# Split rows and fp32r projections in layer 1's attention, normalization in groups of four tiles, routing by eight maxima, in a four-layer transformer kernel on Trainium2

### Which function is being tuned?

```python
for layer in range(4):
    xn = layernorm(x)                       # 2048 x 256
    x = x + attention[layer](xn) + ffn[layer](xn)
```

```python
q, k, v = xn @ Wq, xn @ Wk, xn @ Wv         # 16, 4, 4 heads of 128; the gate is k
y = softmax(causal(rot(q) @ rot(k).T / sqrt(128))) @ v
gl = log_sigmoid(k) / 16                    # decay of the linear attention's state
S = S * exp(gl_t) + softmax(k_t) v_t ;  o_t = softmax(q_t) @ S
out = (0.5 * y + 0.5 * o) @ Wo
```

### What was edited?

Normalization. The 16 tiles go in four groups of four: DVE takes the statistics of group g and then scales group g - 1, while ACT has the root of g - 1. Four PSUM banks instead of two tiles, each for a pair of token tiles; ACT copies a pair at a time. The addition of n2f is done on POOL in four pieces. ACT takes a dummy root first. A normalization can issue loads, split weights and give out the rows' two fp32r halves instead of xT:

```diff
+                def rests(g):
+                    for i in range(g * TG // 2, (g + 1) * TG // 2):
+                        dve.wait_ge(copied, i + 1)
+                        nc.vector.tensor_tensor(pair(halves[1], i), bank(i), pair(halves[0], i),
+                                                ALU.subtract).then_inc(rest_taken, 1)
...
+                for g in range(NGRP + 1):
+                    if g < NGRP:
+                        spread(g)
+                    if halves and g > 1:
+                        rests(g - 2)
+                    if g:
+                        scaled(g - 1)
+                if halves:
+                    rests(NGRP - 1)
...
+            if splits:
+                @block.gpsimd
+                def _(pool):
+                    for i, (of, hi, lo, loaded) in enumerate(splits):
+                        pool.wait_ge(w_rounded, i + 1)
+                        nc.gpsimd.tensor_tensor(lo, of, hi, ALU.subtract).then_inc(w_rest, 1)
...
+                for g in range(NGRP + 1):
+                    if g < NGRP:
+                        root(g)
+                    if g:
+                        for i in range((g - 1) * TG // 2, g * TG // 2):
+                            copy_pair(i)
+                    if g > 1:
+                        for i in range(2 * (g - 2), min(2 * (g - 1), len(splits))):
+                            round_weight(i)
```

```diff
-            normalize(nc, "n1", const["x"], const, xn, xT, 1e-5, False)
...
-            attention_mixed(nc, "a1", const, xT, {k: a["L1_" + k] for k in ("wq", "wk", "wv", "wo", "cos", "sin", "decay")})
...
-            gated_ffn(nc, "f1", const, xT, a["L1_bank"], 8)
...
+            xh, xl = (kept.sb(n, [P, KD, TOK], F32R) for n in ("xh", "xl"))
...
+                    wts, w_loads, splits = mixed_weights(kept, raw, {k: a["L1_" + k] for k in
+                                                                     ("wq", "wk", "wv", "wo", "cos", "sin", "decay")})
+                    xn = raw.sb("xn", [P, NT, D])
+                    normalize(nc, "n1", const["x"], const, xn, None, 1e-5, False, prefetch=w_loads, halves=(xh, xl),
+                              splits=splits)
+                attention_mixed(nc, "a1", const, xh, xl, wts)
+            gated_ffn(nc, "f1", const, None, a["L1_bank"], 8, halves=(xh, xl))
```

```diff
+                def product(to, b, t, hi, lo):
+
+                    parts = [(k, x, w) for k in range(KD) for x, w in ((xh, hi), (xh, lo), (xl, hi))]
+                    for i, (k, x, w) in enumerate(parts):
+                        last = nc.tensor.matmul(to, tokens(b, k, t, x), w[:, k], start=(i == 0), stop=(i == len(parts) - 1))
+                    return last
...
-                    for t in range(QT):
-                        for k in range(KD):
-                            last = nc.tensor.matmul(pv[:, t, :], tokens(b, k, t), wv[:, k, gr * EH:(gr + 1) * EH],
-                                                    start=(k == 0), stop=(k == KD - 1), skip_group_check=True)
-                    last.then_inc(v_done, 1)
+                    product(pkd[:, :], b, t, wvh, wvl).then_inc(v_done, 1)
...
-                    if at[2] is not None:
-                        project_values(at[2])
+                    for phase in range(5, 7):
+                        b = batch_at(slot, phase)
+                        if b is not None:
+                            project_values(b, phase - 5)
...
-                    nc.gpsimd.tensor_tensor(rcos[:, :, :, :], qk[:, :, :, :],
-                                            cos[:, :, :].unsqueeze(2).broadcast_to(wide), ALU.mult).then_inc(pool_chain, 1)
...
+                    after(pool, tt_done, NTT * (n - 1) + 3 if n else 0)
+                    nc.gpsimd.tensor_tensor(src[:, 0, :, :, :], qk[:, :, :, :],
+                                            cos[:, :, :].unsqueeze(2).broadcast_to(wide), ALU.mult).then_inc(pool_chain, 1)
                     pool.wait_ge(pool_chain, 3 * n + 3)
-                    after(pool, tt_done, NTT * (n - 1) + 3 if n else 0)
-                    nc.gpsimd.tensor_tensor(src[:, 0, :, :, :], rcos[:, :, :, :], rsin[:, :, :, :],
+                    nc.gpsimd.tensor_tensor(src[:, 0, :, :, :], src[:, 0, :, :, :], rsin[:, :, :, :],
                                             ALU.add).then_inc(rotated, 1)
```

```diff
+                def eight_best(to, of):
+
+                    for t in range(NT):
+                        nc.vector.max(to[:, t, :], of[:, t, :]).then_inc(chain, 1)
+                    ch.count += NT
+                    dve.wait_ge(chain, ch.count)
+
+                def choose():
+
+                    eight_best(best, key)
+                    last = wide(best[:, :, K - 1:K], E)
...
+                    ch.link(nc.vector.tensor_tensor(sel[:, :, :], above[:, :, :], eq[:, :, :], ALU.add))
...
-                take_best(key, hot, sel, E)
+                choose()
...
-                for j in range(K):
-                    ch.link(nc.vector.tensor_tensor(eq[:, :, :], hot[j][:, :, :], pos[:, :, :], ALU.mult))
-                    ch.link(nc.vector.tensor_reduce(where[:, :, j], eq[:, :, :], AX_X, ALU.add))
+                ch.link(nc.vector.scalar_tensor_tensor(out=key[:, :, :], in0=pos[:, :, :], scalar=1.0, in1=sel[:, :, :],
+                                                       op0=ALU.add, op1=ALU.mult))
+                eight_best(placed, key)
...
-                for j in range(K):
-                    ch.link(nc.vector.tensor_tensor(eq[:, :, :], hot[j][:, :, :], ex[:, :, :], ALU.mult))
-                    ch.link(nc.vector.tensor_reduce(wt[:, :, j], eq[:, :, :], AX_X, ALU.add))
+                each = [P, NT, K, E]
+                ch.link(nc.vector.tensor_tensor(hot[:, :, :, :], key[:, :, :].unsqueeze(2).broadcast_to(each),
+                                                placed[:, :, 0:K].unsqueeze(3).broadcast_to(each), ALU.is_equal))
```

More of the change, by code:

```diff
@@ L2038, in _ @@
                         copy_p(slot)
[L2039 to L2040 removed]
+                    for phase in range(5, 7):
+                        b = batch_at(slot, phase)
+                        if b is not None:
+                            copy_values(b, phase - 5)
                     if at[5] is not None:
```

289 lines of the change are left out of this document (174 added, 115 removed).

### Where does the old version spend its time?

How to read it: one execution, slowest core, us unless ns; L and a number is a source line. 1 busy time by engine, 2 the same in 40 slices (tenths; PEclk the granted TensorE clock), 3 DMA queues, 4 the chain that set the end, 5 groups by cost and what they waited for, 6 DMA issues and landing times. The chain is left out here.

```text
span 2866.2 us, 39016 instructions
## 1 busy us (share of the span) xinstructions
PE 2219.9 (77%) x10912; PEld 1713.4 (60%) x10912; DVE 1375.3 (48%) x4424; ACT 1283.4 (45%) x4054; POOL 940.0 (33%) x1039
## 2 busy tenths in 40 slices
PE   3389999997479999999998984466993306999777
PEld 2267776655247777777787762355882204777666
DVE  3445542225347666766674234653334384555234
ACT  1155553331256666676674121373771103556321
POOL 0266650007144333333340000450005204667235
PEclk9899999998689999999999985787996557999898
DMA  5353323324200000000000100510553103222354
GB/s 215 133 183 104 104 72 93 94 84 132 105 1 1 1 1 1 1 1 1 1 1 26 46 31 2 241 72 18 160 160 100 42 0 110 86 77 72 126 175 134
DMA packets 135697, 215.32 MB, mean 75 GB/s; under 512 B 24814, under 2 KB 105158, under 8 KB 133840
## 3 DMA queue, kind: packets, MB, share of 16 engines
q1 hardware_dynamic: 117072, 168.95, 17.7%
q0 software_dynamic: 18432, 44.05, 4.9%
HBM read 137.44 MB, written 81.79 MB: 76 GB/s over the span
## 5 line engine op out<-in xcount | busy, mean ns | idle before, releaser
L1266 POOL TENSOR_TENSOR a_s<-a_s,a_rinv 128x128 f32<-128x128 f32 (+1 forms) x512 | 245.6, 507 | 189.0 <-DVE a_rinv L1428 185.5
L1373 ACT ACTIVATE a_s<-a_s,a_nmax 128x128 f32<-128x128 f32 (+1 forms) x512 | 227.0, 446 | 120.4 <-DVE a_nmax L1421 120.4
L1421 DVE CUSTOM_DVE_ANT_0 a_s<-a_ring,all_cmask 128x128 f32<-128x128 f32 (+1 forms) x512 | 161.9, 354 | 206.7 <-PE a_ring L1306 206.7
L851 POOL DMA_INDIRECT f_yg<-y,l_slot x128 | 126.5, 988 | 377.6 <-issue 361.6
L1808 POOL TENSOR_TENSOR a_rcos<-a_qk,a_cos 128x1280 f32<-128x1280 f32 x32 | 92.9, 2904 | 399.6 <-ACT a_qk L1982 399.6
L211 POOL DMA_INDIRECT xg<-all_xn,l_slot_d x192 | 194.5, 1013 | 38.8 <-issue 38.8
L2083 DVE CUSTOM_DVE_ANT_0 a_s<-a_pS,all_cmask 128x128 f32<-128x128 f32 (+1 forms) x256 | 81.4, 356 | 211.7 <-PE a_pS L1889 211.5
L605 DVE TENSOR_TENSOR e_hid<-e_gate,e_pG 128x128 f32<-128x128 f32 (+1 forms) x192 | 59.4, 309 | 234.9 <-ACT e_gate L580 234.9
L1324 PE MATMUL a_pv<-a_pT,a_v 128*128 128x256 f32 x512 | 163.2, 402 | 0.7
L494 POOL DMA_INDIRECT e_yg<-y,l_slot x64 | 61.5, 961 | 270.7 <-SPq L468 250.9
L1312 PE MATMUL a_ppT<-all_ident,a_s 128*128 128x128 f32 x768 | 147.9, 304 | 0.0
(11 more groups left out here) (282 smaller groups left out, 6051.3 us busy)
## 6 DMA issues: line engine op xcount, KB each, us to landing
e_xs<-xg SPq DMA_DIRECT2D x176, 128.0 KB, 2.2
y<-e_ys SPq DMA_DIRECT2D x176, 128.0 KB, 1.7
l_wres<-in_L_resident SPq DMA_DIRECT2D x3, 4224.0 KB
xg<-blank_zeros SPq DMA_DIRECT2D x4, 3072.0 KB, 19.2
a_qs<-qk_rows SPq DMA_DIRECT2D x192, 64.0 KB
a_ks<-qk_rows SPq DMA_DIRECT2D x192, 64.0 KB
s_w<-in_L_bank SPq DMA_DIRECT2D x32, 384.0 KB, 4.2
l0e_wres<-in_L_resident SPq DMA_DIRECT2D x4, 2432.0 KB
```

The lines of the kernel that those rows point to most:

```text
L851: nc.gpsimd.indirect_dma_start(out=yg[i % GR][:, :], out_offset=None, in_=y, in_offset=bass.IndirectOffsetOnAxis(ap=slot[:, t, j:j + 1], a ...
L1266: last = nc.gpsimd.tensor_tensor(rows, rows, rinv[:, H % RING, t:t + 1].broadcast_to([P, hi_ - lo_]), ALU.mult)
L1373: last = nc.scalar.activation(s[:, j, lo_:hi_], s[:, j, lo_:hi_], ACT.Exp, scale=-1.0, bias=nmax[:, j, t:t + 1], accum_out=rsum[:, j, t:t ...
L1421: last = nc.vector.tensor_tensor_reduce(s[:, j, lo_:hi_], ring[H % 2][:, lo_:hi_], const["cmask"][:, lo_:hi_], op0=ALU.add, scale=-scale, ...
```

### How long did it take before?

| what | us |
|---|---|
| median of three runs | 2875.21 |
| the three runs | 2864.63, 2875.21, 2876.47 |
| the profiled execution's own time | 2868.05 |
| its span in the profile | 2866.2 |
| mean granted TensorE clock | 0.884 of full |
| busy in the span: PE, PEld, DVE | 2219.9, 1713.4, 1375.3 |
| busy in the span: ACT, POOL | 1283.4, 940.0 |

### What was expected?

Blocks behind barriers, layer 1's steady attention bound by TensorE, normalizations and routings by one engine's chain. -50 - 7 + 0 - 20.5 - 40 = -117.5 gives 2751 from the profile; forecast 2754 us, range 2730 to 2785.

### Did it help?

Change in run time: -3.7%.

The changed kernel takes 2766.38 us, median of four runs (2757.40 to 2772.28), against 2871.45 us (four runs, 2864.63 to 2876.47): a ratio of 0.9633, 95% interval 0.9593 to 0.9672. The forecast was 2754 with a range of 2730 to 2785. The profiled execution took 2761.29 us, its span is 2759.5: 106.7 less than the span of before, where the sum of the forecast was 117.5.

A forecast was written before the change was run, and what follows sets the result against it.

The forecast's parts named there:

- part 5: Normalizations other than layer 1's: grouping, wider copies and layer 2's addition on POOL win 20.5 us, bounds 14 to 25.
- part 3: Layer 1's normalization ahead of the attention: loads sent early, splitting added; first key product after 29 us against 36.0, -7.
- Attention, -50: Layer 1's attention: cheaper projections and moved values win 44 us over seven batches and 6 at the start; bounds 30 to 57.
- The products: Layer 1's attention projections as fp32r: 3.4 us less per batch for queries and keys, 0.8 for values.
- The place of the values: Layer 1's attention: value products moved from group phase 2 to batch phases 5 and 6 win 2.4 us per batch.
- The start: Layer 1's attention from the first key product to the second batch's: some ten cheaper products, 6 us less.
- Rival A: ACT keeps the attention's batch pace, shorter products become TensorE waits; attention wins 25 instead of 50, total 2779; chance 0.18.
- B: Rival: an fp32r pass with a row tile stationary costs 0.43 us; attention loses 64, total 2868; chance 0.03.
- C: Rival: POOL's late rotation makes every attention group wait, beyond 1 us of slack; slower, 2905 if each loses 5.7; chance 0.03.
- Layer 1's FFN, 0: Layer 1's FFN loses the row split, but its first product waits for weights loaded at block start: 0, -2 to +2.
- Routing, -40: The three routings: DVE's bare chain gets shorter with maxima and fewer links, 7 + 12 + 21 us less; bounds 20 to 45.
- The sign of 1.38 us for six passes: Layer 1's attention: lines of the projections would show six fp32r passes in 1.38 us if the forecast was right.

The follow-up runs named there:

- the first experiment: Against the changed kernel, DVE instead of POOL takes the six weight remainders, at the end of layer 1's normalization; 2754.97 us, first key product after 29.1 instead of 35.2.
- The third experiment: Against the changed kernel, layer 2's FFN normalization loses its addition, which DVE does while waiting for the routing's logits; 2768.83 us, the normalization 15.9.
- the experiment: Against the changed kernel, the first of a batch's two value products goes back to batch phase 2; 2789.15 us, batch period 88.3 instead of 85.4.
- the undoing: Against the changed kernel, the routing function of before is restored in all three places; 2808.13 us, the three pieces 41.6 us longer.

### Why was the prediction right, and where it was wrong?

**The total.** The median lies in the range. It is 12 us above the forecast; the span fell by 106.7 us where the sum was 117.5. Of these 10.8 us, 6.2 are layer 1's head and 3.9 layer 2's two normalizations; unchanged code came out 4.2 slower and layer 1's FFN 1.1, and the attention, the routings and the normalization after the linear attention won 4.6 more than forecast. Two sums of the prediction are off, without bearing on this: 4 x 3.4 is 13.6 and not 13.8, and the bounds on the better side add up to 139 and not 147.

**The step that failed** is the price of DVE and POOL side by side, in two places. In part 5 I read from the earlier trace rows that DVE "may wait out one POOL piece or two" and took 2.5 us off; in part 3 I left it out altogether, although the same two engines meet there, and wrote 1.3 us for a group's scaling. The row held the answer, taken apart (the second of its two operations has 256 columns, and not 128 as I wrote):

```profile
1106.51 1.69 DVE L2101 SCALAR_TENSOR_TENSOR a_s<-a_s,a_rinv,a_g 128x128 f32<-128x128 f32 x1
...
1108.12 0.47 DVE L2101 SCALAR_TENSOR_TENSOR a_s<-a_s,a_rinv,a_g 128x256 f32<-128x256 f32 x1
```

The first operation ends 0.15 us after POOL's instruction of 1.54, and the second, with POOL still, takes 0.47: a wait, not a slowdown of both. What the row does not show is that POOL's next instruction can come ahead of DVE's next one. In part 3 that made two waits of 2.4 us in each of two groups, 8 us of DVE's time, of which the first experiment gave back 6.1; with the collision gone, the weights were rounded within 1 us of when the prediction said (11.6 to 13.5, 16 to 18 and 20.3 to 22.3 us).

In part 5 the forecast of 17.1 us was 14.6 and 2.5 for the collision. The third experiment, with neither the addition nor the collision, took 15.9, so 1.3 of the miss are in the normalization itself, and POOL's addition cost 5.0 instead of 2.5. The rule of the Trainium skill ("SBUF — State Buffer", section "Who interferes with whom") that I weighed against the row came nearer by my estimate (5.5 us won instead of 7.5; it was 3.7), but partly by luck: the scalings that I had wait never met POOL, and the small operations of the root mean square, with two operands in SBUF, did.

**Attention, -50:** -51.0. The products: 4.0 us a batch as what the experiment leaves, 4.2 forecast. The means are not quite as I put them: a product takes 1.58 us from its first pass to the next line, not 1.38, since its first pass takes 0.42 where the later ones take 0.23. Counted from the scores ahead of it, which it follows after 0.25 us, a query product costs 0.32 us less than before, near the 0.34 of the sum: from the start of those scores to the line behind the product it is 1028.75 - 1026.92 = 1.83 us, and the same stretch took 2.15 before:

```profile
1054.04 0.60 PE L1889 MATMUL a_pG<-a_tt 128*128 128x256 f32 x2
...
1056.19 1.03 PE L1915 MATMUL a_pout<-a_wo,a_oT 128*128 128x256 f32 x4
```

The place of the values: 2.9 by the experiment, 2.4 forecast, with the next wait for ACT's copy at 1.47 (1021.06) where I had 1.3. The start won 2.6 us, not 6 (65.3 before, 62.7 after, from the first key product to the second batch's); the rest of the attention won 48.4, not 44. That the two misses nearly cancel is luck.

**Rival A** was wrong in what it feared: a pass added costs its whole 0.23 us, and with fewer passes the waits for ACT do not grow. **B:** passes take 0.23 behind the first. **C:** the slack was put at 1 us. ACT had none: in the changed kernel its key copy waits for POOL's rotated rows in 20 groups of about 27, up to 0.5 us. But this does not reach TensorE, and a further delay of 3 us in each group cost nothing.

**Layer 1's FFN, 0:** +1.1, which is within what equal code shows: 155.0 to 157.9 in the runs of this study.

**Normalizations.** -3.3 where -3.5 was forecast for layer 3, nothing for the first one, as forecast, and 6.3 or 7.5 for the 6 after the linear attention, the larger one with the chance of a load. Layer 2's first won 4.4, its second only 2.7 with the load behind it (4.9 us from the last copy to the first logit, after 3.9 before).

**Routing, -40:** -42.1, or 41.6 by the undoing. The maxima cost 0.10 and 0.13 us where I took 0.12 and 0.15, well inside the bounds of 0.07 and 0.33. That the weights get dearer, three operations of 4.42 us at 64 experts, came as put. The sign of 1.38 us for six passes failed, as said; so did that of 29 us to the first key product.

### What carries over to other kernels?

Take apart a row in which one engine's instructions end with another engine's: it may be a wait and not a slowdown. Ask of every operation that is moved to POOL which DVE instructions will start beside it, and try a whole POOL instruction as the price of each. Look for a gap in which an engine can do the moved work alone: DVE's wait for the logits took the addition for nothing. Before a delay is priced, follow its slack to the engine that sets the pace.

### What did the runs show of the hardware?

Not every DVE operation is held by POOL: beside POOL's additions the statistics took their 1.41 us, while scalings of 256 float32 columns from one tile in SBUF and operations of four columns with two operands in SBUF waited out the instruction (2.43 and 2.26 us). The Trainium skill ("SBUF — State Buffer", section "Who interferes with whom") draws the line so: a DVE instruction with two SBUF inputs contends with one of POOL that reads SBUF, one in a two-port mode contends too, and others don't. The rows agree for the statistics and the four-column operations; in which mode the scalings ran no row shows.

Executions of equal code differ in TensorE's granted clock. From the first product of layer 3's attention to the last compute instruction the twelve profiles took 476.6 to 496.3 us, the largest spread of a piece of unchanged code. The run with eight passes and the one with the old normalization hold the two ends, in windows over that stretch (columns as in the earlier trace rows):

```profile
2308.35:2784.97 476.62, 412.41 (x2096) 325.51 (x2096) 206.09 (x879) 200.12 (x677) 259.43 (x385) 0.91 0.36 110
```

```profile
2290.09:2786.42 496.33, 433.98 (x2096) 341.26 (x2096) 206.72 (x879) 200.21 (x677) 259.56 (x385) 0.86 0.34 106
```

The instructions are the same in number; the granted clock is 0.91 and 0.86, and TensorE is busy 21.6 us longer at the lower one. The start of layer 0's attention shows both levels too: the four matmuls of its second product take 1.95 us in the changed kernel and 3.75 in the first experiment. That attention took 312.7 and 319.1 us, but its start alone does not decide: in the run with eight passes these matmuls take the longer time too, and it took 312.9. What decides the clock the runs don't show. Nine executions of the kernel before took 2863.56 to 2881.29 us: a single execution of this kernel can't tell changes of 10 us from its total.
